# One attention stage: score products and maxima turn reordered against copies of relative scores

### What does this kernel compute?

```python
content = jnp.einsum('bhik,bhjk->bhij', q, k) / scale
offsets = jnp.clip(idx[None, :] - idx[:, None], -w, w) + w
rp = jnp.einsum('bhik,rk->bhir', q, Wr) + br          # 257 relative scores a query
pos = jnp.take_along_axis(rp, jnp.broadcast_to(offsets, (b, h, s, s)), axis=-1)
attn = jax.nn.softmax(content + pos, axis=-1)
out = jnp.einsum('bhij,bhjk->bhik', attn, v)
```

### Which lines change?

In TensorE's list, at tile 3 the second scores of tile 4 come ahead of the relative scores of tile 2; at tile 2 the turn of the maxima comes behind the first scores instead of ahead; the relative scores of tile 7 come ahead of the last weighing (and of its wait for the exponentials of tile 7) instead of behind it. ScalarE's list follows: at tile 2 the copy of the maxima comes behind the exponentials of tile 3, at tile 3 the copy of relative tile 2 comes behind the exponentials of tile 4, and the copy of relative tile 7 comes ahead of the wait for the last weighing and of the copy of its result. The number of instructions and all shapes stay.

```diff
                 for t in range(NT_B):
+                    if t < NT_B - 1:
+                        second_scores(g, t + 1, q)
                     if t == TURN_AT + 1:
                         next_relative(TURN_AT)
-                    if t < NT_B - 1:
-                        second_scores(g, t + 1, q)
-                    if t == TURN_AT and live(1):
-                        turn_max(g + 1, NT_B * (g + 4) + TURN_AT if live(4) else NT_B * NG)
                     if live(2):
                         first_scores(g + 2, t)
-                    if t not in (TURN_AT, NT_B - 1):
+                    if t != TURN_AT:
                         next_relative(t)
+                    elif live(1):
+                        turn_max(g + 1, NT_B * (g + 4) + TURN_AT if live(4) else NT_B * NG)
                     if t % 2:
                         pe.wait_ge(expd, NT_B * g + t + 1)
                         weigh(g, t - 1, q % 2)
                         weigh(g, t, q % 2)
-                next_relative(NT_B - 1)
                 if live(1):
                     second_scores(g + 1, 0, (q + 1) % NSL)
                 turn_out(g)
...
                 for t in range(NT_B):
+                    if t < NT_B - 1:
+                        exponentials(g, t + 1)
                     if live(1) and t == TURN_AT:
                         copy_max(g + 1)
-                    if live(4) and t == TURN_AT + 1:
-                        copy_rel(g + 4, TURN_AT, q % 2)
-                    if t < NT_B - 1:
-                        exponentials(g, t + 1)
-                    if live(4) and t not in (TURN_AT, NT_B - 1):
-                        copy_rel(g + 4, t, q % 2)
+                    if live(4) and t != TURN_AT:
+                        for k in ((TURN_AT, t) if t == TURN_AT + 1 else (t,)):
+                            copy_rel(g + 4, k, q % 2)
                 act.wait_ge(weighed, NT_B * g + NT_B)
                 act.activation(outT[:, :], ps[:, 6, :], ACT.Copy).then_inc(out_copied, 1)
-                if live(4):
-                    copy_rel(g + 4, NT_B - 1, q % 2)
                 if live(1):
                     exponentials(g + 1, 0)
```

### Where does the old version spend its time?

The page is one execution under the profiler, slowest core; times in us unless marked ns, Lnnn a source line. Parts: engine busy times, 40 slices in busy tenths (PEclk is TensorE's granted clock), DMA queues, the critical chain, the costliest instruction groups (busy, mean ns, idle before and its releaser), DMA issues. The chain is left out here.

```text
span 1704.6 us, 23986 instructions
## 1 busy us (share of the span) xinstructions
PE 1393.7 (82%) x8053; PEld 798.1 (47%) x8053; DVE 1128.1 (66%) x1963; ACT 947.5 (56%) x1756; POOL 608.9 (36%) x518
## 2 busy tenths in 40 slices
PE   7819888954888858999988389999999999986593
PEld 6304444522444434555545135554455454445483
DVE  1789999579999845555546377777677677722131
ACT  2467777366777525445535246666666566652351
POOL 1259887038888301000003243333333333301203
PEclk8959999886999979999997579999999899996796
DMA  1025553013555100000002565656565556504462
GB/s 57 5 98 199 185 185 125 14 55 123 187 195 184 53 20 10 1 1 1 1 1 81 188 196 184 193 172 195 170 209 175 174 166 191 151 1 108 140 194 75
DMA packets 123894, 198.70 MB, mean 117 GB/s; under 512 B 16276, under 2 KB 93058, under 8 KB 123645
## 3 DMA queue, kind: packets, MB, share of 16 engines
q1 hardware_dynamic: 122125, 193.49, 35.7%
q0 software_dynamic: 1648, 3.68, 0.7%
HBM read 152.93 MB, written 43.81 MB: 115 GB/s over the span
## 5 line engine op out<-in xcount | busy, mean ns | idle before, releaser
L396 POOL TENSOR_TENSOR m_flat<-m_du,m_brow 128x1024 f32<-128x1024 f32 x128 | 306.6, 2406 | 58.4 <-DVE m_hs L673 43.7
L1632 ACT ACTIVATE l_probT<-ps 128x1024 f32<-128x1024 f32 x256 | 260.8, 1021 | 111.9 <-PE ps L1533 110.7
L673 DVE TENSOR_TENSOR_SCAN m_hs<-ps,m_flat 128x1024 f32<-128x1024 f32 x128 | 291.5, 2278 | 0.0
L1443 POOL TENSOR_TENSOR l_band<-l_band,l_rel 128x512 f32<-128x512 f32 x64 | 67.1, 1049 | 349.9 <-DMA l_band<-rel_rows 349.9
L1669 DVE TENSOR_REDUCE l_seen<-ps 128x1 f32<-128x128 f32 (+2 forms) x192 | 119.5, 622 | 105.8 <-PE ps L1504 105.8
L568 ACT ACTIVATE ps<-m_delta,m_rate 128x1024 f32<-128x1024 f32 x128 | 143.2, 1120 | 78.9 <-DVE m_hs L673 78.6
L460 PE MATMUL ps<-ident,m_hs 128*128 128x128 f32 x512 | 85.3, 290 | 93.7 <-DVE m_hs L673 91.1
L1671 DVE TENSOR_REDUCE l_seen<-ps 128x1 f32<-128x768 f32 (+2 forms) x192 | 118.5, 617 | 55.1 <-PE ps L1504 27.6
L578 ACT ACTIVATE m_turned<-ps,m_c_cols 128x128 f32<-128x128 f32 x512 | 144.4, 363 | 13.1 <-PE ps L460 12.8
L1544 PE MATMUL ps<-l_probT,l_vhead 128*32 128x512 f32 x1024 | 138.9, 615 | 8.7 <-ACT l_probT L1632 4.9
L472 PE MATMUL ps<-m_work,ident 128*128 128x512 f32 x256 | 145.1, 649 | 0.0
(11 more groups left out here) (264 smaller groups left out, 2639.1 us busy)
## 6 DMA issues: line engine op xcount, KB each, us to landing
m_brow<-b_rows SPq DMA_DIRECT2D x128, 512.0 KB, 3.8
l_band<-rel_rows SPq DMA_DIRECT2D x64, 768.0 KB, 5.6
rel_rows<-l_rel SPq DMA_DIRECT2D x64, 514.0 KB, 6.1
e_w<-in_w SPq DMA_DIRECT2D x23, 512.0 KB, 3.4
qk_parts<-p_part SPq DMA_DIRECT2D x9, 512.0 KB, 2.7
l_qs<-qk_parts SPq DMA_DIRECT2D x96, 48.0 KB
l_kl<-qk_parts SPq DMA_DIRECT2D x96, 48.0 KB
l_kr<-qk_parts SPq DMA_DIRECT2D x96, 48.0 KB
```

What stands on the lines that cost most here:

```text
L396: pool.tensor_tensor(drive[:, g % RING, :], du[:, m, b * SEQ:(b + 1) * SEQ], brow[:, g % RING, :], ALU.mult)\
L673: dve.tensor_tensor_scan(hs[:, g % 3, :], ps[:, pair:pair + 2, :].rearrange("p a t -> p (a t)"), drive[:, g % RING, :], 0.0, ALU.mult, ALU ...
L1632: act.activation(probT[:, t % NPB, :].rearrange("p (c t) -> p c t", t=CH), ps[:, bank:bank + 2, :], ACT.Exp)\
```

### What were the times without the change?

| | before |
|---|---|
| time, median of 3 runs | 1702.3 us (1697.81 to 1706.27) |
| the profiled execution | 1706.27 us, span 1704.6 us |
| TensorE busy, whole span | 1393.7 us (82%) |
| ScalarE busy, whole span | 947.5 us (56%) |
| VectorE busy, whole span | 1128.1 us (66%) |
| stretch 1000 to 1200 us: TensorE, ScalarE, VectorE busy | 193.97, 132.84, 143.87 us |
| the same stretch: granted clock, DMA share | 0.99, 0.60 |
| turned maxima (L1513), one a group | x32, first at 986.4, last at 1506.4 us |

### Did it help?

New time over old: 1.0168, so slower.

The kernel after takes 1726.67 us (median; 1724.5 to 1730.23), the kernel before in the same comparison 1700.72 us: 26 us more by these medians of four executions each. The ratio, 1.0168 with a 95% interval of 1.0149 to 1.0187, puts it at 1.7%, or 28.6 us; over all 21 executions of the kernel after the median is 1730.68 us (1724.5 to 1733.26).

What follows compares the result with a forecast made beforehand. TensorE, nearly full (193.97 of 200 us busy), was taken as the bound: 1.25 us a group added, part absorbed by SyncE's queue, net some 0.65 us in 28 groups, 18 us, giving 1720 us, between 1704 and 1734.

Steps and rivals of the forecast that it cites:

- The step on tile 3: At tile 3, relative scores wait in bank 7 for tile 2's copy, now behind tile 4's exponentials: about 0.9 us lost.
- The step on tile 7: At tile 7, relative scores ahead of the weighing wait for tile 6's copy: weighing and what follows some 0.35 us later.
- taking copy 7 out of the group's tail: At the group's end, claimed to give little back, as the next exponentials wait for the result's copy anyway.
- The two together: The delays at tiles 3 and 7 summed on TensorE's own list: 1.25 us a group.
- The step on what is hidden: SyncE's queue, 17.0 us a group, already made TensorE wait; absorbing part of 1.25 us leaves some 0.65 us in 28 groups.
- The rival: New waits fall inside queue-imposed time; tile 7's earlier copy saves about 10 us: 1692 us. Chances: faster 0.07, within 0.5% 0.13.

### Why was the prediction right, and where it was mis-sized?

**The main cause.** The kernel is 26 us (1.7% by the ratio) slower because TensorE, which works in program order, now stands still twice in each group for the one PSUM bank that all relative scores share, until ScalarE has copied the relative scores before out of it. A group, from one turn of the maxima to the next, takes 17.63 us, where it took 16.13 before when nothing disturbed it. At tile 3, ScalarE's copy of relative tile 2 was moved behind exponentials of 1.02 us, and TensorE idles 0.85 us before relative tile 3: 1.00 us of the 1.50. At tile 7, the relative scores were moved ahead of the last weighing and wait for the copy of tile 6, which stands behind exponentials as it did before: 0.49 us. With only the 0.38 us copy of relative tile 2 put back ahead of the exponentials, and TensorE's list left as changed, a group took 16.83 us instead of 17.63 and the kernel 1708.2 us instead of 1726.7. ScalarE's order is thus 0.80 us of the 1.50, and TensorE's own new order the other 0.70: 0.49 at tile 7 and 0.2 at tile 3, where relative tile 2 is now made shortly before relative tile 3.

**The step on tile 3**, that the copy stands behind the exponentials and some 0.9 us is lost a group, was right in mechanism and nearly in size. With tile 3 changed alone, each group took 17.13 us against 16.13 undisturbed before: 1.00 us. The forecast's own two times, 1105.9 and 1104.92, are 0.98 us apart; it rounded them down to 0.9. The Trainium skill, "Perfetto Trace Analysis", section "Optimization Strategy", advises to find the gaps on the engine in question and the semaphore that ends them; the trace agrees here in that one gap, 0.85 us before the relative product of tile 3 and released by ScalarE's copy, accounts for the greater part of the 1.50 us a group.

**The step on tile 7**, that the relative scores ahead of the last weighing wait for the copy of tile 6, for 0.35 us, was right in mechanism and too small: 0.49 us. The forecast had counted from the end of the copy and the product, and left out that TensorE does not go on the moment the copy ends: the copy started at 1106.70 and took 0.38 us, the product started at 1107.14 and the weighing at 1107.35, 0.27 us between the end of the copy and the weighing where the forecast allowed 0.13. That taking copy 7 out of the group's tail gives little back was right: with tile 7 changed alone a group took 16.62 us, the whole 0.49 more than 16.13.

**The two together** were put at 1.25 us a group and measured at 1.50: each group took 17.63 us after, 16.13 in undisturbed groups before. The two places changed alone add up to the whole (1.00 and 0.49). In 28 groups that is 42 us against 35 forecast; with the queue relieved in both kernels (query loads left out), their difference was 38.7 us.

**The step on what is hidden**, 0.6 us of 1.25 in 28 groups, about 17 us, was right in kind and too large. SyncE's queue, which waits for its stores to land, set a pace of about 17.0 us in many groups of the kernel before. Taking 2.14 us a group out of the queue made that kernel 10.4 us faster and the changed one no faster, and TensorE's wait for the turned maxima, which the forecast expected to go, fell from 10.5 to 1.6 us with the change. The loss that did not show was 38.7 - 26 = 13 us by the medians of four executions, and 10 us by the ratio (28.6 us). Two things in the forecast's 17 us were not the queue at a fixed pace. First, the pace is not fixed: with the copy of relative tile 2 put back, groups took 16.83 us throughout, while the queue waited for ScalarE's copies only 4.6 us in 400. Second, the forecast had taken the average group of the kernel before, 16.77 us, as the queue's doing; but two groups in it took 20.84 and 22.93 us, where the granted clock was down:

```profile
1200.00:1210.00 10.00, 10.00 (x51) 4.97 (x52) 4.62 (x14) 5.07 (x9) 3.05 (x4) 0.67 0.67 198
...
1330.00:1340.00 10.00, 8.13 (x39) 5.47 (x32) 5.65 (x17) 3.45 (x6) 3.00 (x4) 0.64 0.56 158
```

(Stretches of the kernel before: start and end, length, busy us and count of TensorE, its weight loads, VectorE, ScalarE and GpSimd, granted clock, DMA share, GB/s.) In 1200 to 1205 and in 1335 to 1340 us the granted clock was 0.50, the lower of the two levels (1.2 GHz); from 1190 to 1200 and from 1320 to 1330 us it had been 0.99 and 1.00, with TensorE busy for 8.49 and 9.86 of 10 us. Some 11.5 us of that profiled execution stood over 16.13 us in those two groups, and 6.4 us in ten others. In the seven other traces no stretch of 10 us between 1010 and 1480 us was below 0.97.

So a part of what the forecast and the difference of 13 us put down to the queue goes with the clock: kept to executions with a mean granted clock of 0.906 or more, leaving out the query loads gave the kernel before 7 us (1695.6 to 1688.7) and not 10.4. What lowers the clock in the kernel before was not tested. The parts cannot simply be added either, since six groups of 16.13 us followed the one of 20.84: that the queue had got ahead while TensorE was slow would fit and was not tested.

Both errors are of terms of the sum and point the same way, 4 us too little added (35 against 38.7) and 4 too much taken off (17 against 13 by the medians), which leaves 26 instead of 18.

**The rival**, that new waits fall wholly into time the queue imposes and the earlier copy of tile 7 helps, fell. With tile 7 changed alone the time was 1704.2 us beside 1704.1: nothing gained, and 0.49 us a group of TensorE's list lost, of which the total shows little (3.5 us at a granted clock of 0.906 or more). What the rival had right is that hiding happens at all, and it is enough for a loss of half a microsecond a group, not for one and a half.

**What the prediction did not see**: the later turn of the maxima, to which it gave no price, costs 0.72 us a group when made alone (groups of 16.85 us, 1709.9 us), again by the shared bank. In the whole change that cost is nil, because second scores were moved into the gap.

The kernels but one lie near one line. Against the time of an undisturbed group the medians rise by 24 to 29 us for each microsecond, counted from the first: 16.13 us and 1690.0 (queue relieved), 16.62 and 1704.2, 16.83 and 1708.2, 16.85 and 1709.9, 17.13 and 1718.0, 17.63 and 1726.7 to 1728.7. Only the kernel before stands off it, 16.13 us and 1700.4 to 1704.1: there the queue and not TensorE's list sets the pace in many groups. (With tile 7 changed alone some groups still took 16.8 to 17.1 us; with lists of 16.8 us and more the queue added next to nothing.) The kernel before also scatters more: 1695.31 to 1713.76 us in 31 executions, the changed one 1724.5 to 1733.26 in 21. The scatter goes with the granted clock: 1700.3 us in the 15 executions with a mean of 0.906 or more, 1709.2 us in the 16 with 0.904 or less.

### What carries over to other kernels?

When several producers share one PSUM bank, the copy that frees it is worth more than its own length (here 0.38 us of copy and 0.80 us a group): place it in the copying engine's list right after its product rather than behind a long instruction that nobody awaits sooner, and leave room in the producer's list between two products for that copy. Before adding up new waits, find the period of an undisturbed repetition of the loop for each engine and each queue, from single neighbouring marks and not from an average that may hold a lowered clock; when two are nearly as long as each other, as here (16.13 and about 17.0 us), part of an added wait does not show. Compare executions at like granted clock before a difference of a few microseconds is put down to a queue. Changing one place at a time can show costs that the whole change does not have, since another moved piece of work fills the gap.

### What did the runs show of the hardware?

A cast of 128x8 elements on VectorE took up to seven times as long beside GpSimd's work. In the kernel after (timeline, VectorE and GpSimd):

```profile
1108.91 1.05 POOL L1443 TENSOR_TENSOR l_band<-l_band,l_rel 128x512 f32<-128x512 f32 x1 [5.51 <-DMA l_band<-rel_rows]
1108.97 1.02 DVE L1684 CAST l_nparts<-l_nmax 128x8 bf16<-128x8 f32 x1
...
1110.52 1.27 POOL L1448 TENSOR_TENSOR l_band<-l_band,l_inside 128x512 f32<-128x512 f32 x1
1110.60 1.21 DVE L1684 CAST l_nparts<-l_nmax 128x8 bf16<-128x8 f32 x1
1111.73 0.24 POOL L1436 COPY l_vhead<-v 128x64 f32<-128x64 f32 x1
1111.85 0.17 DVE L1687 TENSOR_TENSOR l_nmax<-l_nmax,l_nparts 128x8 f32<-128x8 f32 x1
1112.05 0.17 DVE L1684 CAST l_nparts<-l_nmax 128x8 bf16<-128x8 f32 x1
```

The same cast of 128x8 elements takes 0.17 us alone and 1.02 or 1.21 us when it begins just behind a GpSimd operation of 1.05 or 1.27 us, and ends with it. The Trainium skill, "SBUF — State Buffer", section "Terms", says that VectorE and GpSimd take a shared port pair in turn, held for a whole instruction, so that the loser blocks; the trace agrees, since each slow cast ends within 0.05 us of the GpSimd operation. It costs nothing that can be seen here: it lies in the splitting of the maxima, whose turn on TensorE comes 3 us later (1115.22 us), and the groups stay at 17.63 us.
